# Cross attention mask added on TensorE as an identity product, with one plain minimum per head on VectorE

## The chip, the cores and the metric

The kernel runs on one core of a Trainium2 chip. The metric is the device time of one execution in microseconds. Before the change the median of three runs is 2112.86 us (2112.03 to 2113.81). One further execution was profiled; all rows come from it.

## The reference, cut to what matters

One decoder layer with layer norm behind each part: self attention, cross attention, and a mixture of eight experts in which each expert picks its tokens. There are 16 batches of 256 rows, width 512, 16 heads of 32. The change touches the masked scores of the cross attention:

```
energy = einsum('nqhd,nkhd->nhqk', q, k)          # q from x, k from the context
energy = where(mask == 0, -1e20, energy)
attn   = softmax(energy / sqrt(512), axis=3)
out    = einsum('nhqk,nkhd->nqhd', attn, v)
```

## The kernel before, in words

There are two phases. In the attention phase (up to about 1226 us) each batch goes through a self slot and a cross slot of 16 steps each, one head per step; the expert phase follows and is not touched.

All engines walk through the same list of slots, each with an order written out by hand. The loop variable `i` counts batches; the self slot of `i` works on batch `i`, the cross slot of `i` on batch `i - 1`. A head goes through these stages:

- TensorE, `scores` (L407): two products of 128 query rows by 256 keys into one PSUM bank, `head0` to `head3` in turn. The operands are in fp32r. The sign is turned, so that the maximum becomes a minimum. TensorE issues the scores two heads ahead: at step p it issues those of head p + 2, so those of the first two cross heads stand in the self slot.
- VectorE, `row_max` (L657): for each half one fused pass, which adds the mask tile (`maskb` for a cross head, `causal` for a self head), writes the sum back into the bank and keeps the running minimum in `nmax`. It is one head ahead.
- ScalarE, `exponentiate` (L838): two exponentials from the bank into `pr`, with the row sums.
- TensorE, `transpose_probs` (L420): four turning products (three for a self head) of `pr` against `ident`, back into the same bank.
- VectorE or ScalarE, `copy_probs` (L666, L847): the bank into `pt`.
- TensorE, `weigh` (L436): after every four heads, 16 products with the values; `spread_sums` (L445) brings the inverse sums into place.

Between these TensorE fills its steps with `fill_first` and `fill_second`: the projections (L492, L506, L459), the turning of rows (L467, L517) and the router's products (L526, L535). Copies of their results (L857, L861, L853) stand in ScalarE's queue between the exponentials.

The mask comes as int32 by DMA into `maskraw`. `convert_mask` (L720) on VectorE makes `maskb` from it, 1e20 where the mask is zero and 0 elsewhere, in bf16, one half at step 0 and one at step 4 of the self slot; it counts on `mask_done`. SyncE issues the loads and the stacking of the operands (`stack`, L346). GpSimd makes the constants at the start (L945 to L953) and counts them on `consts_pool`.

Of the kernel before, what the change touches and what calls it, by code (L numbers as in the profile page):

```python
# [15 lines left out]
BF16 = mybir.dt.bfloat16  # L16
I32 = mybir.dt.int32
ACT = mybir.ActivationFunctionType
ALU = mybir.AluOpType
AX = mybir.AxisListType  # L20

P = 128
B = 16
T = 256
TT = T // P
# [4 lines left out]
HG = P // HD  # L30
# [30 lines left out]
def parts(i):  # L61
    return {
        "self": within(i, 0, B), "cross": within(i, 1, B + 1), "post": within(i, 2, B + 2),
        "prep": within(i, 1, B + 1), "wo": within(i, 0, B), "qkv": within(i, -1, B - 1),
    }
# [51 lines left out]
def at(i, kind, h):  # L117


    if h < 0:  # L120
        i, kind, h = (i, "self", h + H) if kind == "cross" else (i - 1, "cross", h + H)
    elif h >= H:
        i, kind, h = (i, "cross", h - H) if kind == "self" else (i + 1, "self", h - H)
    return (i, kind, h) if parts(i)[kind] else None


def heads_before(i, kind, per=1):

    if isinstance(i, int):
        slots = sum(parts(j)[k] for j in range(FIRST, i) for k in ("self", "cross"))  # L130
        return (slots + (kind == "cross" and parts(i)["self"])) * (H // per)
    return i * (2 * H // per) - (H // per if kind == "self" else 0)


def on_act(kind, h):

    return h % 4 == 1 if kind == "cross" else (h % 2 == 1 or h in (2, 6))


def copies_by(act, i, kind, h):  # L140

    if isinstance(i, int):
        slots = {k: sum(parts(j)[k] for j in range(FIRST, i)) for k in ("self", "cross")}
        slots["self"] += kind == "cross" and parts(i)["self"]
    else:
        slots = {"self": i + (kind == "cross"), "cross": i - 1}
    each = {k: sum(on_act(k, j) == act for j in range(H)) for k in slots}
    return (slots["self"] * each["self"] + slots["cross"] * each["cross"]
            + sum(on_act(kind, j) == act for j in range(h + 1)))
# [8 lines left out]
def hold(eng, sem, n):  # L158


    if not isinstance(n, int):
        eng.compute_val(n)
        eng.wait_ge(sem, 1)
    wait(eng, sem, n)


def attention_phase(nc, io, x2_dram, acc_dram, lgt):
    ctx = ExitStack()
    with ctx:
        def sb(name, shape, dt=F32):  # L170
            return ctx.enter_context(nc.sbuf_tensor(name, shape, dt))

        def sem(name):
            return ctx.enter_context(nc.semaphore(name))
# [10 lines left out]
        bo = sb("bo", [P, D])  # L185
        bs = sb("bs", [P, 1])
        ident = sb("ident", [P, P])
        causal = sb("causal", [P, T], BF16)
        half = sb("half", [P, TT])

# [14 lines left out]
        maskb = sb("maskb", [P, TT, T], BF16)  # L205
# [7 lines left out]
        nmax = sb("nmax", [P, H, TT])  # L213
# [6 lines left out]
        hb = [ctx.enter_context(nc.psum_tensor(f"head{k}", [P, 512], F32)) for k in range(HG)]  # L220
# [7 lines left out]
        consts_pool = sem("consts_pool")  # L228
# [8 lines left out]
        pool_zero = sem("pool_zero")  # L237
# [7 lines left out]
        scored = sem("scored")  # L245
        maxed = sem("maxed")
# [20 lines left out]
        mask_done = sem("mask_done")  # L267
# [123 lines left out]

        @block.tensor
        def _(pe):
            pe.wait_ge(consts_pool, 5)

            def scores(i, kind, h):
                s = hb[h % HG]
                b = i if kind == "self" else i - 1
                if h < HG:
                    pe.wait_ge(stacked[kind][h], (b + 1) * 2 * HG * 16)  # L400
                four_back = (i, kind, h - HG) if h >= HG else at(i, kind, h - HG)
                if four_back:
                    act = on_act(*four_back[1:])
                    pe.wait_ge(copied[act], copies_by(act, *four_back))
                for t in range(TT):
                    w = P if kind == "self" and t == 0 else T
                    last = nc.tensor.matmul(s[:, t * T:t * T + w], qs[kind][:, h % HG, h // HG, t * P:(t + 1) * P],  # L407
                                            ks[kind][:, h % HG, h // HG, 0:w],
                                            start=t == 0, stop=True, skip_group_check=True)
                last.then_inc(scored, 1)  # L410

            def transpose_probs(i, kind, h):
# [203 lines left out]
            def slot(i, kind, filler):  # L616
                for p in range(H):
                    if at(i, kind, p + 2):
                        scores(*at(i, kind, p + 2))
                    if p % HG == 2 and at(i, kind, p - 3):  # L620
                        j, k, h = at(i, kind, p - 3)
                        spread_sums(j, k, h // HG)
                    if at(i, kind, p):
                        transpose_probs(i, kind, p)
                    filler(i, p)
                    if p % HG == 0 and at(i, kind, p - 1):
                        j, k, h = at(i, kind, p - 1)
                        weigh(j, k, h // HG)
# [9 lines left out]
        def _(dve):  # L638
# [9 lines left out]
            def row_max(i, kind, h):  # L648

                if kind == "self" and h == 0 and isinstance(i, int) and i == 0:  # L650
                    dve.wait_ge(consts_pool, 5)
                hold(dve, scored, heads_before(i, kind) + h + 1)
                for t in range(TT):
                    w = P if kind == "self" and t == 0 else T
                    blocked = maskb[:, t, :] if kind == "cross" else causal[:, T - w:T]
                    part = hb[h % HG][:, t * T:t * T + w]
                    last = nc.vector.tensor_tensor_reduce(out=part, in0=part, in1=blocked, scale=1.0, scalar=TOP,  # L657
                                                          op0=ALU.add, op1=ALU.min, accum_out=nmax[:, h, t:t + 1])
                last.then_inc(maxed, 1)
# [128 lines left out]
            def slot(i, kind, filler):  # L788
                for p in range(H):
                    if at(i, kind, p + 1):  # L790
                        row_max(*at(i, kind, p + 1))
                    if p % HG == 3 and at(i, kind, p - 4):
                        j, k, h = at(i, kind, p - 4)
                        normalize(j, k, h // HG)
                    if at(i, kind, p - 1) and not on_act(*at(i, kind, p - 1)[1:]):
                        copy_probs(*at(i, kind, p - 1))
                    if p % HG == 0 and at(i, kind, p - 1):
                        j, k, h = at(i, kind, p - 1)
                        invert(j, k, h // HG)
                    filler(i, p)  # L800
# [143 lines left out]
        def _(pool):  # L944
            nc.gpsimd.memset(bdraw, 0.0).then_inc(consts_pool, 1)  # L945
            nc.gpsimd.memset(ws[:], 0.0).then_inc(consts_pool, 1)
            nc.gpsimd.memset(bs[:], 0.0).then_inc(consts_pool, 1)
            nc.gpsimd.memset(ident[:], 0.0).then_inc(pool_zero, 1)
            nc.gpsimd.memset(causal[:], 0.0).then_inc(pool_zero, 1)
            pool.wait_ge(pool_zero, 2)  # L950
            nc.gpsimd.affine_select(out=ident[:], in_=ident[:], compare_op=ALU.not_equal, fill=1.0, base=0,
                                    pattern=[[-1, P]], channel_multiplier=1).then_inc(consts_pool, 1)
            nc.gpsimd.affine_select(out=causal[:, P:T], in_=causal[:, P:T], compare_op=ALU.is_ge, fill=CAUSAL, base=0,  # L953
                                    pattern=[[-1, P]], channel_multiplier=1).then_inc(consts_pool, 1)
# [713 lines left out]
def decoder_layer(nc, io, out):  # L1668
    x2_dram = nc.dram_tensor("x2_rows", [B, T, D], F32, kind="Internal").ap()
    acc_dram = nc.dram_tensor("acc_rows", [B, T, D], F32, kind="Internal").ap()  # L1670
    with nc.sbuf_tensor("lgt", [P, B, TT, E], F32) as lgt:
        attention_phase(nc, io, x2_dram, acc_dram, lgt)
        expert_phase(nc, io, x2_dram, acc_dram, lgt, out)
# [42 lines left out]
```

## Time and profile before

| what | value |
|---|---|
| median of three runs | 2112.86 us |
| profiled execution | 2108.79 us |
| its span, first to last instruction | 2107.1 us |
| TensorE busy | 1907.7 us, 91% |
| VectorE busy | 1310.2 us, 62% |
| ScalarE busy | 1098.9 us, 52% |
| GpSimd busy | 397.1 us, 19% |
| L657 with maskb, 128x256, 512 times | 206.5 us |
| L407 of cross heads, 128x256, 512 times | 130.9 us |

The busy times are shares of the whole span, both phases together. The ends of TensorE's products are modelled and products overlap one another, so its busy share is an upper view; the time from the start of one row to the start of the next tells what a product costs. For VectorE too the next instruction may begin before the one ahead ends.

### The profile page before, as it was taken

The page shows a single profiled execution, that of the slowest core. Times are in us where ns is not written, and L with a number is a line of the kernel's source. Part 1 is how long each engine was busy: PE and PEld are TensorE (multiplying, and loading weights), DVE is VectorE, ACT ScalarE, POOL GpSimd, SP SyncE. Part 2 cuts the span into 40 slices and gives each one's busy share as a digit, 9 for nine tenths or more (in the row PEclk, how much of TensorE's full clock was granted, in tenths as well). Part 3 has the DMA queues.
Part 4 walks back from the last instruction along what each step waited for, and adds up shares of the span by engine and source line. Part 5 has one row for each costly group of instructions (what it writes and reads, how often), then busy time and mean ns, then how long its engine had stood idle before and what let it go on. Part 6 is the DMA issues. An engine that isn't in the chain of part 4 may idle for free. (4 is left out here: it accounts for less than half of the span.)

```text
span 2107.1 us, 41930 instructions
## 1 busy us (share of the span) xinstructions
PE 1907.7 (91%) x12543; PEld 1442.6 (68%) x12543; DVE 1310.2 (62%) x4030; ACT 1098.9 (52%) x3113; POOL 397.1 (19%) x486
## 2 busy tenths in 40 slices
PE   4889999999999999999999741799999999999995
PEld 3676777677667767766776521687888878787884
DVE  2567777777777777777767668445344443535366
ACT  2576666666656766666676430344434343444441
POOL 1112122122212221221221130001102111111143
PEclk8999999999999999999999875899999999999998
DMA  7456665756665666657566430124143332324184
GB/s 206 111 143 151 166 166 140 172 140 164 153 159 150 152 155 158 164 150 163 140 158 166 103 127 20 61 99 146 66 139 124 120 125 100 105 100 144 64 280 180
DMA packets 103997, 291.22 MB, mean 138 GB/s; under 512 B 22336, under 2 KB 28608, under 8 KB 95296
## 3 DMA queue, kind: packets, MB, share of 16 engines
q1 hardware_dynamic: 96640, 272.06, 47.7%
q0 software_dynamic: 7232, 17.83, 3.2%
q8 instruction: 38, 0.62, 0.1%
q14 instruction: 87, 0.71, 0.1%
HBM read 122.03 MB, written 33.55 MB: 74 GB/s over the span
## 5 line engine op out<-in xcount | busy, mean ns | idle before, releaser
L838 ACT ACTIVATE pr<-head,nmax 128x256 f32<-128x256 f32 (+1 forms) x1024 | 452.5, 456 | 180.7 <-DVE nmax L657 178.6
L420 PE MATMUL head<-ident,pr 128*128 128x128 f32 x1792 | 288.0, 278 | 42.7 <-ACT pr L838 42.2
L1557 ACT ACTIVATE h<-h,b1t 128x512 f32<-128x512 f32 x128 | 88.1, 688 | 401.1 <-PE h L1313 399.3
L1444 DVE TENSOR_TENSOR h_lo<-h,h_hi 128x512 fp32r<-128x512 f32 x128 | 88.7, 693 | 329.0 <-ACT h_hi L1561 329.0
L666 DVE COPY pt<-head 128x512 f32<-128x512 f32 (+1 forms) x288 | 184.6, 641 | 119.4 <-PE outT L436 118.1
L420 PEld LDWEIGHTS head<-ident,pr 128*128 128x128 f32 x1792 | 203.6, 140 | 67.3 <-ACT pr L838 64.4
L657 DVE CUSTOM_DVE_ANT_0 head<-head,maskb 128x256 f32<-128x256 f32 x512 | 206.5, 445 | 27.4 <-PE head L407 26.3
L838 ACT ACTIVATION_READ_ACCUMULATOR pr<-head,nmax 128x1 f32 x1024 | 215.8, 211 | 0.0
L1283 PE MATMUL y<-w_hi,h_hi 128*128 128x512 f32 x512 | 205.6, 402 | 0.5
L657 DVE CUSTOM_DVE_ANT_0 head<-head,causal 128x128 f32<-128x128 f32 (+1 forms) x512 | 172.2, 378 | 51.3 <-PE head L407 35.8
L1313 PE MATMUL h<-fxt_hi,w_hi 128*128 128x512 f32 x512 | 199.9, 390 | 1.4 <-DVE fxt_lo L1433 1.4
L1283 PE MATMUL y<-w_hi,h_lo 128*128 128x512 f32 x512 | 199.7, 390 | 0.0
L1283 PE MATMUL y<-w_lo,h_hi 128*128 128x512 f32 x512 | 199.5, 390 | 0.0
L1313 PE MATMUL h<-fxt_lo,w_hi 128*128 128x512 f32 x512 | 199.2, 389 | 0.0
L1313 PE MATMUL h<-fxt_hi,w_lo 128*128 128x512 f32 x512 | 199.2, 389 | 0.0
L407 PE MATMUL head<-ks_self,qs_self 128*128 128x128 f32 (+1 forms) x512 | 173.2, 420 | 16.0 <-DMA ks_self<-kp_lo 16.0
L968 POOL COPY rspread<-rinv 128x256 f32<-128x256 f32 x128 | 53.2, 416 | 622.2 <-DVE rinv L670 622.1
L407 PEld LDWEIGHTS head<-ks_self,qs_self 128*128 128x128 f32 x512 | 89.6, 191 | 115.3 <-issue 87.8
L847 ACT COPY pt<-head 128x384 f32<-128x384 f32 (+1 forms) x224 | 115.8, 517 | 64.8 <-PE head L420 64.3
L657 DVE DVE_READ_ACCUMULATOR2_ANT nmax<- 128x1 f32 x1024 | 143.6, 140 | 0.0
L407 PE MATMUL head<-ks_cross,qs_cross 128*128 128x256 f32 x512 | 130.9, 337 | 6.8 <-DMA qs_cross<-xt_lo 6.7
L506 PE MATMUL fill<-wv,xtf 128*128 128x512 f32 x256 | 133.2, 605 | 0.0
(224 smaller groups left out, 3988.1 us busy)
## 6 DMA issues: line engine op xcount, KB each, us to landing
w1raw<-in_w SPq DMA_DIRECT2D x32, 1024.0 KB, 5.7
w2raw<-in_w SPq DMA_DIRECT2D x32, 1024.0 KB, 4.8
qs_self<-qp_hi SPq DMA_DIRECT2D x128, 128.0 KB, 2.4
qs_self<-qp_lo SPq DMA_DIRECT2D x128, 128.0 KB, 2.4
ks_self<-kp_hi SPq DMA_DIRECT2D x128, 128.0 KB, 2.4
ks_self<-kp_lo SPq DMA_DIRECT2D x128, 128.0 KB, 2.4
ks_cross<-kp_hi SPq DMA_DIRECT2D x128, 128.0 KB, 2.4
ks_cross<-kp_lo SPq DMA_DIRECT2D x128, 128.0 KB, 2.4
```

The lines of the kernel that those rows point to most:

```text
L407: last = nc.tensor.matmul(s[:, t * T:t * T + w], qs[kind][:, h % HG, h // HG, t * P:(t + 1) * P], ks[kind][:, h % HG, h // HG, 0:w], start ...
L420: last = nc.tensor.transpose(hb[h % HG][:, col:col + P], pr[h % 2][:, t * T + k * P:t * T + (k + 1) * P], ident[:])
L506: last = nc.tensor.matmul(ps[:, :], xtf[:, c, t * P:(t + 1) * P], wv[:, c, :], start=c == 0, stop=c == C - 1)
L657: last = nc.vector.tensor_tensor_reduce(out=part, in0=part, in1=blocked, scale=1.0, scalar=TOP, op0=ALU.add, op1=ALU.min, accum_out=nmax[: ...
L666: nc.vector.tensor_copy(pt[h % HG][:, 0:w], hb[h % HG][:, 0:w]).then_inc(copied[False], 1)
L838: last = nc.scalar.activation(pr[h % 2][:, t * T:t * T + w], hb[h % HG][:, t * T:t * T + w], ACT.Exp, scale=-1.0, bias=nmax[:, h, t:t + 1] ...
L847: nc.scalar.copy(pt[h % HG][:, 0:w], hb[h % HG][:, 0:w]).then_inc(copied[True], 1)
L968: nc.gpsimd.tensor_copy(rspread[:, :, :].rearrange("p t (h d) -> p (t h) d", d=HD), rinv[:, g, :, :].rearrange("p t h -> p (t h)").unsquee ...
L1283: last = nc.tensor.matmul(yp[s][:, :], hp[k][a][:, s * P:(s + 1) * P], w2[g % 2][x][:, m, :], start=f == 0 and n == 0, stop=f == FC - 1 an ...
L1313: last = nc.tensor.matmul(hps[k][:, :], w1[g % 2][a][:, c, m * P:(m + 1) * P], xt[x][:, c, :], start=c == 0 and n == 0, stop=c == C - 1 an ...
L1444: nc.vector.tensor_tensor(hp[f % 2][1][:], h[:, :], hp[f % 2][0][:].bitcast(F32), ALU.subtract).then_inc(h_split, 1)
L1557: nc.scalar.activation(h[:, :], hps[f % 2][:, :], ACT.Gelu_apprx_tanh, bias=b1t[:, e, f:f + 1]).then_inc(gelu, 1)
```

## The change

TensorE first puts the whole mask into the bank of a cross head: one product of the bf16 identity `identb` with `maskb` as 512 columns. The two score products then add to it. VectorE takes one plain minimum over both halves and writes nothing back. Self heads are as before. TensorE waits for `mask_done` ahead of cross head 0, and GpSimd makes `identb` at the start.

```diff
             def scores(i, kind, h):
...
+                if kind == "cross":
+                    if h == 0:
+                        pe.wait_ge(mask_done, i * TT)
+                    nc.tensor.matmul(s[:, :], identb[:], maskb[:, :, :].rearrange("p t k -> p (t k)"),
+                                     start=True, stop=False, skip_group_check=True)
                 for t in range(TT):
                     w = P if kind == "self" and t == 0 else T
                     last = nc.tensor.matmul(s[:, t * T:t * T + w], qs[kind][:, h % HG, h // HG, t * P:(t + 1) * P],
                                             ks[kind][:, h % HG, h // HG, 0:w],
-                                            start=t == 0, stop=True, skip_group_check=True)
+                                            start=kind == "self" and t == 0, stop=True, skip_group_check=True)
...
             def row_max(i, kind, h):
...
+                if kind == "cross":
+                    dve.wait_ge(scored, heads_before(i, kind) + h + 1)
+                    nc.vector.tensor_reduce(nmax[:, h, :], hb[h % HG][:, :].rearrange("p (t k) -> p t k", t=TT), AX.X,
+                                            ALU.min).then_inc(maxed, 1)
+                    return
                 hold(dve, scored, heads_before(i, kind) + h + 1)
                 for t in range(TT):
-                    w = P if kind == "self" and t == 0 else T
-                    blocked = maskb[:, t, :] if kind == "cross" else causal[:, T - w:T]
+                    w = P if t == 0 else T
+                    blocked = causal[:, T - w:T]
...
+            nc.gpsimd.memset(identb[:], 0.0).then_inc(pool_zero, 1)
             nc.gpsimd.memset(causal[:], 0.0).then_inc(pool_zero, 1)
-            pool.wait_ge(pool_zero, 2)
+            pool.wait_ge(pool_zero, 3)
+            nc.gpsimd.affine_select(out=identb[:], in_=identb[:], compare_op=ALU.not_equal, fill=1.0, base=0,
+                                    pattern=[[-1, P]], channel_multiplier=1).then_inc(consts_pool, 1)
```

## Rows read from the trace of the kernel before

**Rows 1.** The head of the page: span, busy times, granted clock in 40 slices

```profile
span 2107.1 us, 41930 instructions
...
PE 1907.7 (91%) x12543; PEld 1442.6 (68%) x12543; DVE 1310.2 (62%) x4030; ACT 1098.9 (52%) x3113; POOL 397.1 (19%) x486
...
PEclk8999999999999999999999875899999999999998
```

**Rows 2.** Table by stretches: start:end length, then PE, PEld, DVE, ACT, POOL busy

```profile
565.67:602.70 37.03, 36.28 (x302) 29.09 (x300) 28.32 (x101) 24.59 (x83) 11.46 (x13) 1.00 0.56 145
602.70:638.72 36.02, 33.74 (x222) 21.75 (x221) 25.80 (x98) 23.08 (x86) 4.41 (x10) 1.00 0.72 164
```

**Rows 3.** TensorE's waits, cross slot 565.67 to 602.70: total, times, longest

```profile
PE head L420 <- ACT pr L838: 0.7, 3, 0.3
```

**Rows 4.** Prices on TensorE, chain of waits and timeline: start, length, what

```profile
1383.72 2.72 PE h L1313 x12
...
1309.69 8.33 PE cp L1270 x128
...
573.88 0.41 PE L407 MATMUL head<-ks_cross,qs_cross 128*128 128x256 f32 x2
574.12 0.38 PE L445 MATMUL outT<-ident,rspread 128*128 128x128 f32 x2
```

**Rows 5.** Timeline of TensorE, early in the cross slot

```profile
567.75 0.48 PE L407 MATMUL head<-ks_cross,qs_cross 128*128 128x256 f32 x2
568.46 0.55 PE L420 MATMUL head<-ident,pr 128*128 128x128 f32 x3 [0.22 <-ACT pr L838]
...
569.20 0.48 PE L407 MATMUL head<-ks_cross,qs_cross 128*128 128x256 f32 x2
569.86 0.66 PE L420 MATMUL head<-ident,pr 128*128 128x128 f32 x4 [0.18 <-ACT pr L838]
...
571.67 0.50 PE L407 MATMUL head<-ks_cross,qs_cross 128*128 128x256 f32 x2
572.01 0.49 PE L420 MATMUL head<-ident,pr 128*128 128x128 f32 x3
```

**Rows 6.** Timeline of TensorE and ScalarE, late in the cross slot

```profile
594.62 0.80 PE L407 MATMUL head<-ks_cross,qs_cross 128*128 128x256 f32 x2
595.76 0.66 PE L420 MATMUL head<-ident,pr 128*128 128x128 f32 x4 [0.34 <-ACT pr L838]
...
597.57 0.80 PE L407 MATMUL head<-ks_cross,qs_cross 128*128 128x256 f32 x2
598.21 0.49 PE L420 MATMUL head<-ident,pr 128*128 128x128 f32 x3
...
594.19 0.59 ACT L857 CAST kp_hi<-fill 128x512 fp32r<-128x512 f32 x1
594.67 0.49 ACT L838 ACTIVATE pr<-head,nmax 128x256 f32<-128x256 f32 x1
```

**Rows 7.** Timeline of VectorE, and its group of the one wide reduction

```profile
600.74 0.69 DVE L666 COPY pt<-head 128x512 f32<-128x512 f32 x1 [0.49 <-PE outT L436]
601.34 0.68 DVE L700 SCALAR_TENSOR_TENSOR x<-x,fill 128x512 f32<-128x512 f32 x1
601.94 0.42 DVE L657 CUSTOM_DVE_ANT_0 head<-head,maskb 128x256 f32<-128x256 f32 x1
...
602.66 0.14 DVE L657 DVE_READ_ACCUMULATOR2_ANT nmax<- 128x1 f32 x1
...
L1345 DVE TENSOR_REDUCE rmax<-lgt 128x32 f32<-128x256 f32 x1 | 0.4, 420 | 0.0
```

**Rows 8.** TensorE's waits in the last two cross slots, 1144 to 1226

```profile
PE head L407 <- DMA qs_cross<-xt_lo: 6.7, 3, 3.7
PE head L420 <- ACT pr L838: 3.9, 6, 1.2
```

**Rows 9.** Timeline of TensorE, its first product

```profile
13.42 1.09 PE L467 MATMUL fill<-ident,xln 128*128 128x128 f32 x4 [13.42 <-DVE xln L686]
```

More of the change, by code:

```diff
@@ L187, in attention_phase @@
         ident = sb("ident", [P, P])
+        identb = sb("identb", [P, P], BF16)
         causal = sb("causal", [P, T], BF16)
@@ L393, in _ @@
         def _(pe):
-            pe.wait_ge(consts_pool, 5)
+            pe.wait_ge(consts_pool, 6)
             def scores(i, kind, h):
@@ L650, in row_max @@
                 if kind == "self" and h == 0 and isinstance(i, int) and i == 0:
-                    dve.wait_ge(consts_pool, 5)
+                    dve.wait_ge(consts_pool, 6)
+                if kind == "cross":
[3 more added lines that the diff above has]
+                    return
                 hold(dve, scored, heads_before(i, kind) + h + 1)
                 for t in range(TT):
-                    w = P if kind == "self" and t == 0 else T
-                    blocked = maskb[:, t, :] if kind == "cross" else causal[:, T - w:T]
+                    w = P if t == 0 else T
+                    blocked = causal[:, T - w:T]
                     part = hb[h % HG][:, t * T:t * T + w]
```

## The prediction

> **What bounds the kernel now.** I read the head of the page first. TensorE is busy 1907.7 of 2107.1 us, and its digits of granted clock stand at 9 (the rows show 1.0, its 2.4 GHz level) through the attention phase [rows 1]. A busy share is only a hint, since TensorE's ends are modelled, so the question is whether anything but TensorE's own stream sets the pace where the change is made. That is the cross slot (16 heads, from the first cross score to the first self score), of which there are 16, one per batch.
>
> The table by stretches gives one steady batch: a cross slot of 37.03 us and a self slot of 36.02 us, a period of 73.05 us [rows 2]. In the cross slot TensorE is busy 36.28 us, VectorE 28.32, ScalarE 24.59. The list of waits of TensorE for that slot has one row: 0.7 us in three waits, all for ScalarE's exponentials; none for VectorE, none for a DMA [rows 3]. So in a cross slot TensorE's instruction stream is the clock, and the time of VectorE, which the change shortens, lies beside it. Of the 16 cross slots, 14 are of this steady kind (the next one has the same three waits); the last two have little filler work and are looser [rows 8]. The expert phase behind them is untouched.
>
> **The change, part by part.** The sum is made against the profiled execution, 2108.79 us, of which the span is 2107.1 and 1.7 lies around it; the median of the runs shown, 2112.86, is 4.1 us more, and I carry that difference over at the end.
>
> 1. *Added on TensorE: one product of 128x512 bf16 ahead of each cross head's two score products,* 16 x 16 = 256 in all. No bank-wide bf16 product is in the trace. The nearest row is that of the same number of columns in fp32r: 12 of them, each with its own weights, take 2.72 us, 0.227 each [rows 4]. A product of 256 columns with its load takes half of that (two scores in 574.12 - 573.88 = 0.24) [rows 4], so columns are what is paid. I take 0.227. Upper end: its identity load is not hidden; 128 bf16 loads with 5 columns each take 8.33 us, 0.065 each [rows 4], so 0.292. Lower end: bf16 columns pass at twice the pace of fp32r, which no row shows, and 512 cost what 256 do, 0.12. Gross per cross slot: 16 x 0.227 = 3.63 us.
> The Trainium skill ("TensorE: Matmul & The Clock Gate", Back-to-back issue gap) says that a sustained stream of bf16 load and product pairs of 512 columns comes to about 131 ns each, against 216 ns for the lone gap. The row of 0.227 speaks for the second figure; by the first the gross would be 16 x 0.131 = 2.10 us a slot, which is close to my lower end, and it is told as a rival below.
>
> 2. *Loads that hide.* Where the scores follow the 128*32 products or a fresh wait, they take 0.34 us (571.67 to 572.01) instead of 0.24 [rows 5, 4]: the load of the query weights is open by 0.10. With the mask product ahead, that load lies beside it, and the shorter bf16 load is open instead. That is so at about five heads of 16. I take half, 0.25 us a slot; ends 0 and 0.5.
>
> 3. *Waits that are filled.* The extra columns come between a head's scores and its turning, so they fill the waits for exponentials.
> First two waits: from the scores at 567.75 to the turning at 568.46 is 0.71, from those at 569.20 to 569.86 is 0.66, where the undisturbed gap is 0.34 (571.67 to 572.01) [rows 5]. So 0.37 + 0.32, and about 0.03 for the slower restart: 0.72. ScalarE is working off a queue there that does not wait for the mask products. Three of these (heads 0, 1, 2) come before or between, 3 x 0.227 = 0.68, and all of it goes into the hole.
> Third wait: 594.62 to 595.76 is 1.14, against 0.64 for the same sequence at 597.57 to 598.21, so 0.50 is lost [rows 6]. The exponential that it waits for (594.67) stands in ScalarE's queue behind the copy of kp_hi (594.19) and the copy of the spread sums, and those are released by TensorE itself [rows 6]. Only the one mask product that comes after that release fills the hole: 0.23 back.
> VectorE's quicker maximum does not help here, as the exponential is not waiting for it.
>
> 4. *Removed and added on VectorE.* Two fused passes of a cross head run from 601.94 to 602.66, 0.72 us, where the read of the last accumulator begins (0.14 long, beside the next instruction), so the result is there 0.86 after the start [rows 7]. They become one minimum over 128x512 from PSUM. No minimum of that size is in the trace. A reduction of 256 elements takes 0.420 us, twice that is 0.84 and the upper end; the lower is those 0.42 once; a copy of 512 from PSUM takes 0.69 (begun at 600.74), and the next instruction begins 0.60 after it [rows 7]. The copy is nearest in size and source, so I take 0.69, and 0.60 of VectorE's time. That saves 0.12 of occupancy and 0.17 of latency per head: 2 us of VectorE per slot, beside TensorE, hence nothing on the path. If the cover were gone (VectorE as the clock) it would be worth 256 x 0.12 to 256 x 0.17, 31 to 44 us; at 0.84 the minimum would cost what the passes do, also nothing.
>
> 5. *Moved: the wait on the mask.* TensorE now waits for mask_done before cross head 0, at the 14th step of the self slot; the conversion is done at that slot's step 4 on VectorE, ten heads earlier. Behind the waiting instruction would stand all of TensorE, but no release is near: nothing. The wait of the next conversion (for scored) is on the count, which is reached no earlier relative to the stream. No DMA is added. The stacking DMAs of the self operands are issued from the last projections to the next slot; these lie before five or six mask products, so they get 1 us more time, not less, and they show in no wait now [rows 3].
>
> 6. *Start.* Two GpSimd instructions for the bf16 identity (about 0.3 us by the neighbours) ahead of a TensorE whose first product is at 13.42 and is released by VectorE [rows 9]. Nothing; with no cover, 0.5 us.
>
> *The sum.* A steady slot: 3.63 - 0.68 - 0.23 - 0.25 = 2.47 us. Fourteen: 34.6. In the last two slots TensorE waits 3.9 us for exponentials and 6.7 for operands by DMA [rows 8]; mask products fill what stands behind them in the queue, and of 2 x 3.63 I take that two thirds vanish: +2.4. Together +37.0: 2145.8 for an execution like the profiled one, 2149.9 as a median. Forecast: 2150, slower by 1.8%.
>
> With both ends: lowest, 16 x 0.12 = 1.92, less 0.36, 0.12 and 0.25, is 1.19 a slot, 14 x 1.19 + 1 = +18, 2131. Highest, 16 x 0.292 = 4.67, less 0.72 and 0.29, is 3.66, 14 x 3.66 + 4 = +55, 2168.
>
> **The rivals.**
> *Nothing is filled.* The waits move along with the stream (ScalarE's backlog slips as its own inputs from TensorE slip), and every mask product counts: 256 x 0.227 = +58, 2171. For it: in the third hole that is mostly so already. Against: at the first two ScalarE runs without a pause. With open loads and partial filling the same region is reached.
> *A cheaper product.* 512 bf16 columns at the cost of 256 in fp32r: +18, 2131, as above. Against it stands that 12 products of 512 columns need 2.72 us; for it only that the operand is half as wide.
> By the skill's 131 ns (same section) it would be 2.10 - 0.39 - 0.13 - 0.25 = 1.33 a slot, an estimate of +20, 2133.
> *The head chain is the real clock, and it gets faster.* If each cross head's turn were set by score, maximum, exponential, turning, then each would gain 0.17 us of latency and the mask product would lie in idle time: 256 x 0.17 = 43.5, 2069. It decides from the point where TensorE idles over 0.23 us at every head. The trace shows three waits in 16 heads, of 0.7 us in all [rows 2, 3]; only the last slot comes near.
> *VectorE becomes the bound.* The wide minimum could be far slower than a copy. If it cost 1.5 us, VectorE would need 28.3 - 16 x 0.72 + 16 x 1.5 = 40.8 us in a slot in which TensorE needs 39.5 to 40.7: +1 to 2 us on top of the above and new waits at each head, some 2180 to 2190. Against: the reduction of 256 elements takes 0.420 us [rows 7], far from that pace.
> *The self slots absorb it too.* TensorE idles 36.02 - 33.74 = 2.3 us there [rows 2]. Were that to vanish, 0.2 us a batch would remain, +2: no change. But these holes begin heads after the last mask product, and what releases them moves with TensorE.
>
> **How the numbers follow.** Forecast 62%, with a range of its own of 2136 to 2163; nothing filled or loads open 21%; cheaper product 6%; VectorE the bound 3%; chain the clock 5%; absorbed 3%. What a measurement of this kernel can tell from no change is about 0.2%, 4 us. So slower 0.92, within 0.2% 0.03, faster 0.05. The range that holds 8 in 10 leaves out the faster and the absorbed case, the slow VectorE and the outer half of the cheap product: 2128 to 2173.
>
> **What would show it.** A steady cross slot of about 39.5 us and a self slot as before. The mask product's line with some 0.22 us between it and the scores. The two waits early in the cross slot gone, the third halved. VectorE's time at the maximum down from 0.72 to 0.60 a head, and ScalarE waiting more. The forecast is wrong if the steady cross slot grows by less than 1.5 us or more than 3.7, or if the self slot moves by over half a microsecond.

## The result and the profile after

The changed kernel takes 2138.82 us (median of 4 runs, 2136.11 to 2141.77) against 2112.45 us before: ratio 1.0125, 95% interval 1.0110 to 1.0141, so 23 to 30 us slower. The forecast was 2150 in a range of 2128 to 2173. The profiled execution took 2139.95 us, its span is 2138.2.

The head of the page after, the costliest group of VectorE that is new, and the row of VectorE's instruction queue:

```profile
span 2138.2 us, 41423 instructions
...
PE 1952.5 (91%) x12709; PEld 1478.0 (69%) x12799; DVE 1272.8 (60%) x3262; ACT 1097.7 (51%) x3113; POOL 392.4 (18%) x488
...
PEclk8999999999999999999999985799999999999998
...
q14 instruction: 35, 0.29, 0.0%
...
L660 DVE TENSOR_REDUCE nmax<-head 128x2 f32<-128x512 f32 x256 | 175.3, 685 | 44.1 <-PE head L413 43.4
```

TensorE has 45 us more work and VectorE 37 us less [rows 1]. The new minimum takes 685 ns, what was assumed. TensorE's granted clock is 1.00 in the steady slots before and after (the number behind the busy times in the rows below). The last but one row did not seem to matter at first; it decides a part of the story below.

The table by stretches, the steady cross slot and self slot that answer to [rows 2] (behind the five busy times stand the granted clock, the DMA share and GB/s):

```profile
579.45:618.42 38.97, 38.85 (x311) 31.04 (x314) 26.06 (x53) 24.43 (x83) 11.30 (x13) 1.00 0.55 143
618.42:653.91 35.49, 33.78 (x223) 21.95 (x222) 25.70 (x96) 23.27 (x86) 4.53 (x10) 1.00 0.70 159
```

The cross slot went from 37.03 to 38.97 us, with TensorE idle for 0.1 us in place of 0.75. The self slot got shorter. Before, self slots wandered (35.6 to 36.05 us); after, they stand at 35.5. So I compare means over 12 batches, from the second cross slot's first score to the 14th's: (1074.74 - 202.41) / 12 = 72.69 us before, (1100.20 - 207.28) / 12 = 74.41 after. That is +1.72 us a batch, where the forecast had +2.47. By the same means the cross slot grew from 36.95 to 38.95 and the self slot shrank from 35.74 to 35.46. This period repeats far better than the total (three kernels below have 74.41 to 74.42), and the experiments are read by it.

TensorE's waits in these 12 batches, of the kernel before and of the changed one (total, times, longest):

```profile
PE head L420 <- ACT pr L838: 26.6, 68, 0.8
PE outT L436 <- DVE pt L666: 3.3, 9, 0.6
```

```profile
PE head L426 <- ACT pr L849: 18.6, 36, 0.8
```

The waits for exponentials lost 8.0 us, 0.67 a batch: about the 0.7 of [rows 3], as the steady cross slot after has no wait left, and what remains stands in the self slots. The waits for VectorE's copy of pt are gone, which no step of the forecast had foreseen.

TensorE's timeline after, early, in the middle and late in the cross slot; it answers to [rows 4, 5, 6]:

```profile
582.94 0.38 PE L409 MATMUL head<-maskb,identb 128*128 128x512 bf16 x1
582.97 0.59 PE L413 MATMUL head<-ks_cross,qs_cross 128*128 128x256 f32 x2
583.51 0.66 PE L426 MATMUL head<-ident,pr 128*128 128x128 f32 x4
...
587.66 0.39 PE L409 MATMUL head<-maskb,identb 128*128 128x512 bf16 x1
587.70 0.58 PE L413 MATMUL head<-ks_cross,qs_cross 128*128 128x256 f32 x2
588.12 0.38 PE L451 MATMUL outT<-ident,rspread 128*128 128x128 f32 x2
...
595.93 0.39 PE L409 MATMUL head<-maskb,identb 128*128 128x512 bf16 x1
595.96 0.59 PE L413 MATMUL head<-ks_cross,qs_cross 128*128 128x256 f32 x2
596.39 0.60 PE L426 MATMUL head<-ident,pr 128*128 128x128 f32 x4
...
610.41 0.38 PE L409 MATMUL head<-maskb,identb 128*128 128x512 bf16 x1
610.44 0.58 PE L413 MATMUL head<-ks_cross,qs_cross 128*128 128x256 f32 x2
611.15 0.66 PE L426 MATMUL head<-ident,pr 128*128 128x128 f32 x4
```

Of the 256 mask products 166 have a row of their own (12709 rows of TensorE against 12543); all 256 weight loads have one (12799), so a head without a mask row has its product all the same. The starts of score rows are no longer a good mark (0.03 us behind the mask product, as if both ran at once); the start of the next kind of row is. In mid stream, mask and scores take 588.12 - 587.66 = 0.46 us, the scores alone took 0.24 [rows 4]: the product costs 0.22. After the 128*32 products they take 596.39 - 595.93 = 0.46 too, but the scores alone took 0.34 there [rows 5]: it costs 0.12. Where a load was open, its whole 0.10 is hidden, not half. From the first cross score to the fourth head's there were 6.00 us before (565.67 to 571.67) and are 5.91 now (579.45 to 585.36), three mask products included.

Read so, the loss is explained, but not its size: something gave TensorE back some 0.4 us a batch in the self slots.

### The profile page after: what moved, and what is told of

The parts are those of the page before. It is cut to its first block and busy times, and to the rows that moved or that the text cites. A ratio compares the mean times of both kernels' runs of the same rounds, so it can differ in the third digit from the quotient of the medians.

```text
span 2138.2 us, 41423 instructions
## 1 busy us (share of the span) xinstructions
PE 1952.5 (91%) x12709; PEld 1478.0 (69%) x12799; DVE 1272.8 (60%) x3262; ACT 1097.7 (51%) x3113; POOL 392.4 (18%) x488
## 5 line engine op out<-in xcount | busy, mean ns | idle before, releaser
L660 DVE TENSOR_REDUCE nmax<-head 128x2 f32<-128x512 f32 x256 | 175.3, 685 | 44.1 <-PE head L413 43.4
L413 PE MATMUL head<-ks_self,qs_self 128*128 128x128 f32 (+1 forms) x512 | 177.6, 429 | 15.7 <-DMA ks_self<-kp_lo 15.7
L413 PE MATMUL head<-ks_cross,qs_cross 128*128 128x256 f32 x512 | 151.3, 377 | 3.8 <-DMA qs_cross<-xt_lo 3.8
L864 ACT COPY rsb<-outT 128x256 f32<-128x256 f32 x128 | 47.6, 372 | 163.3 <-PE outT L451 162.6
```

The lines of the kernel that those rows point to most:

```text
L660: nc.vector.tensor_reduce(nmax[:, h, :], hb[h % HG][:, :].rearrange("p (t k) -> p t k", t=TT), AX.X, ALU.min).then_inc(maxed, 1)
```

## The experiments

Each expectation stood before its run. The total is given with its ratio to the kernel before, measured beside it, and with the period.

**Product and minimum apart.** `e1_no_product` leaves the mask product out (the cross scores stay unmasked):

```diff
-                    nc.tensor.matmul(s[:, :], identb[:], maskb[:, :, :].rearrange("p t k -> p (t k)"),
-                                     start=True, stop=False, skip_group_check=True)
...
-                                            start=kind == "self" and t == 0, stop=True, skip_group_check=True)
+                                            start=t == 0, stop=True, skip_group_check=True)
```

> The changed kernel without the mask product: cross scores stay unmasked, VectorE takes the one plain minimum. My theory (TensorE's stream is the clock, VectorE's part is worth only the 0.25 us per batch by which its copies came late): 0 to 6 us below the kernel before, 2107 to 2112; VectorE busy about 8 us less. Rival 'the head chain is the clock': 0.17 us at each of 256 heads, 40 us below. Rival 'the plain minimum costs something': above the kernel before.

Measured: ratio 0.9981 (0.9971 to 0.9991), 4 us faster, 72.29 us a batch. The rival in which the head chain is the clock is out, as it wanted 40 us. The minimum side of the change is a gain of 0.40 us a batch (72.69 less 72.29), a little more than expected.

`e2_both` has the mask product and keeps the fused passes (the mask is added twice):

```diff
-                if kind == "cross":
-                    dve.wait_ge(scored, heads_before(i, kind) + h + 1)
-                    nc.vector.tensor_reduce(nmax[:, h, :], hb[h % HG][:, :].rearrange("p (t k) -> p t k", t=TT), AX.X,
-                                            ALU.min).then_inc(maxed, 1)
-                    return
...
-                    w = P if t == 0 else T
-                    blocked = causal[:, T - w:T]
+                    w = P if kind == "self" and t == 0 else T
+                    blocked = maskb[:, t, :] if kind == "cross" else causal[:, T - w:T]
```

> The mask product on TensorE and, as in the kernel before, the two fused passes on VectorE (the mask is added twice). It gives the product alone. My theory: the same steady cross slot as the changed kernel to 0.3 us, total 2138 to 2146. If part of the early and late holes was filled by VectorE being quicker and not by the columns, the waits for exponentials stay and it comes out above 2148.

Measured: ratio 1.0136 (1.0121 to 1.0151), 2143.44 us, 74.96 us a batch. The cross slots are as in the changed kernel (38.95 us); the waits for exponentials are filled without the quick minimum (18.6 us in its own 12 batches, 208.51 to 1108.04, which is the changed kernel's figure). So the columns fill the holes. But the self slots are long again (35.5 to 36.3) and these waits are back, from the list of TensorE's waits of that stretch:

```profile
PE outT L442 <- DVE pt L672: 5.4, 9, 0.7
```

**What a product costs once the holes are full.** `e3_twice` issues it twice:

```diff
                     nc.tensor.matmul(s[:, :], identb[:], maskb[:, :, :].rearrange("p t k -> p (t k)"),
                                      start=True, stop=False, skip_group_check=True)
+                    nc.tensor.matmul(s[:, :], identb[:], maskb[:, :, :].rearrange("p t k -> p (t k)"),
+                                     start=False, stop=False, skip_group_check=True)
```

> The mask product is issued twice per cross head, so a second 256 products are paid where the early holes are already filled. My theory: each costs 0.215 to 0.227 us of TensorE, +48 to +58 us on the changed kernel (2187 to 2197), a little less in the two loose slots. If the small price of the change comes from a cheap bf16 product (0.13 us or less) rather than from filled holes: +33 us or less (2172 or below).

Measured: ratio 1.0336 (1.0323 to 1.0349), 2185.32 us, 77.52 us a batch. The second set of 16 costs 77.52 - 74.41 = 3.11 us, 0.194 each, and the total rises by 45 to 46.5 us, a little under the expected 48. The pitch in its timeline:

```profile
605.84 0.39 PE L409 MATMUL head<-maskb,identb 128*128 128x512 bf16 x1
606.07 0.38 PE L411 MATMUL head<-maskb,identb 128*128 128x512 bf16 x1
```

0.23 us from the first to the second, and the whole group of mask and scores grew from 0.46 to 0.68 (605.84 to 606.52), so 0.22: the bf16 product is not cheap. That the mean is 0.194 fits what was left of the holes in the changed kernel: 0.28 us of the third (611.15 - 610.41 - 0.46) and 0.11 of an early one (583.51 - 582.94 - 0.46). 16 x 0.22 less these 0.39 is 3.13. The first set cost only 74.41 - 72.29 = 2.12, 0.13 each. So the holes and loads are what makes the change cheaper than its columns, and the rival of the cheap product is out. The 131 ns of the Trainium skill ("TensorE: Matmul & The Clock Gate", Back-to-back issue gap) are not what this stream pays.

**The load.** `e4_mask_last` puts the mask product behind the scores:

```diff
                                             ks[kind][:, h % HG, h // HG, 0:w],
-                                            start=kind == "self" and t == 0, stop=True, skip_group_check=True)
+                                            start=t == 0, stop=True, skip_group_check=True)
+                if kind == "cross":
+                    last = nc.tensor.matmul(s[:, :], identb[:], maskb[:, :, :].rearrange("p t k -> p (t k)"),
+                                            start=False, stop=True, skip_group_check=True)
                 last.then_inc(scored, 1)
```

> The mask product after the two score products instead of ahead of them; same work. If the load of the query weights hides beside a leading mask product (0.1 us at about five heads a slot), that is lost again: +6 to +10 us on the changed kernel (2145 to 2149). If the gain has nothing to do with the load: 2139 within 3 us. What would speak for a different cause: below the changed kernel.

Measured: ratio 1.0142 (1.0127 to 1.0158), 2144.93 us, 75.00 us a batch with equally calm self slots. By the period the leading place is worth 0.59 us a batch, about 8 us over 14; the totals (1.0142 against 1.0125, each with an interval of 0.0015 either way) can't tell 4 from 8. That the load is the cause is seen in its rows. Behind the 128*32 products:

```profile
598.94 0.50 PE L411 MATMUL head<-ks_cross,qs_cross 128*128 128x256 f32 x2
599.28 0.39 PE L415 MATMUL head<-maskb,identb 128*128 128x512 bf16 x1
599.51 0.60 PE L427 MATMUL head<-ident,pr 128*128 128x128 f32 x4
```

The scores take their 0.34 again and the group 0.57, where the changed kernel had 0.46; in mid stream both orders take 0.46 (590.57 to 591.03). Five or six heads at 0.11 make the 0.59.

**Which heads matter to VectorE.** The 0.4 to 0.55 us of the minimum were still open. My second theory was the late heads. `e8_plain_late` takes the minimum only at heads 12 to 15, `e9_plain_early` only at 0 to 11; all have the product.

```diff
-                if kind == "cross":
+                if kind == "cross" and h >= 12:        # e9: h < 12
```

> The mask product at every head, the plain minimum only at heads 12 to 15, the two fused passes at heads 0 to 11 (there the mask is added twice). With fused passes everywhere the steady batch took 74.96 us (mean of 12), with the plain minimum everywhere 74.41. New theory: the 0.55 comes from VectorE being late at the start of the self slot, so the last heads bring most of it: 74.4 to 74.6 a batch, and no wait of TensorE for VectorE's copies of pt. Rival: it is gained evenly over the slot: 74.8, and the waits for pt stay.

> The counterpart: plain minimum at heads 0 to 11, fused passes at 12 to 15, the mask product at every head. Theory of the late heads: 74.8 to 75.0 us a batch, waits for pt as with fused passes everywhere. Rival of the even gain: 74.55.

Measured: 2136.82 us (1.0114, 1.0095 to 1.0133) and 2137.12 us (1.0117, 1.0098 to 1.0137), both 74.42 us a batch, the changed kernel's own period, and neither waits for pt. The first result fits the late heads and refutes the even gain; the second refutes the late heads (74.8 to 75.0 was expected). Both theories have fallen: four late minima give all of it, and so do twelve early ones without the late four.

**Three heads and four.** `e5_first_three` has product and minimum at heads 0, 1, 2 only, `e10_four` at 0, 1, 2 and 13; at the others the kernel before.

```diff
-                if kind == "cross":
+                if kind == "cross" and h in (0, 1, 2):        # e10: (0, 1, 2, 13)
```

> Mask product and plain minimum only at cross heads 0, 1 and 2, which by my theory of filled holes cost nothing; the other heads as in the kernel before. Theory: the kernel before within 0.2% (2109 to 2115), the two early waits gone. Rival, that the holes are not filled by the columns: 48 products at 0.22 us, +10 us.

> As the one before with head 13 too, whose product should fall into the third wait. Theory: no cost for the fourth either, and VectorE gets 0.12 us ahead before the self slot, so 0 to 4 us below the kernel before. Rival: +3.5 us for 16 more products.

Measured: with three heads ratio 1.0051 (1.0031 to 1.0071), 2124.34 us, 73.52 a batch; with four 0.9976 (0.9966 to 0.9987), 2108.58 us, 72.34 a batch. The first is a miss: 2109 to 2115 was expected, and the rival of unfilled holes would have fitted it by its total. One head more makes it 16 us faster. But the cross slots are equal (36.87 and 36.88, no longer than before); the self slots differ, 36.85 to 35.48. VectorE's timeline at the start of a self slot, first with three heads, then with four:

```profile
611.61 0.68 DVE L678 COPY pt<-head 128x512 f32<-128x512 f32 x1
615.81 0.30 DVE L669 CUSTOM_DVE_ANT_0 head<-head,causal 128x128 f32<-128x128 f32 x1 [3.52 <-issue]
```

```profile
602.51 0.68 DVE L678 COPY pt<-head 128x512 f32<-128x512 f32 x1
603.28 0.30 DVE L669 CUSTOM_DVE_ANT_0 head<-head,causal 128x128 f32<-128x128 f32 x1
```

Between these two rows VectorE's loop over the batches jumps back. With three heads it stands still for 3.5 us, and TensorE's products with pt wait 1.5 us for what is late. The loop runs eleven times and jumps back ten times; the standstill is there at all ten, and not where the loop ends. The same place in the kernel before and in the changed one:

```profile
604.61 0.68 DVE L666 COPY pt<-head 128x512 f32<-128x512 f32 x1
607.88 0.30 DVE L657 CUSTOM_DVE_ANT_0 head<-head,causal 128x128 f32<-128x128 f32 x1 [2.59 <-PE head L407]
```

```profile
620.29 0.68 DVE L677 COPY pt<-head 128x512 f32<-128x512 f32 x1
621.10 0.30 DVE L668 CUSTOM_DVE_ANT_0 head<-head,causal 128x128 f32<-128x128 f32 x1
```

The trace puts the 2.59 us of the kernel before down to TensorE's scores. They had been there since about 605.2 (they begin at 604.44 and take 0.79). It was the instructions that were late. In all kernels with the standstill the instruction queue q14 moves 86 or 87 packets, in the others 35 or 36. The row of the kernel before (packets, MB, share), for the whole span and for 330 to 1030 us, which lies between the first and the last jump back:

```profile
q14 instruction: 87, 0.71, 0.1%
...
q14 instruction: 46, 0.38, 0.2%
```

The four other kernels with the standstill (two of them follow below) also move 46 packets in that stretch. The others move none, but for one packet in `e3_twice`, whose first jump back is only at 331: there the instructions of the whole loop stay where they are, and with the standstill part of them is fetched anew in every batch. One of these packets lands between 605.29 and 607.88, while VectorE stands still.

A fused head has three VectorE instructions more than a plain one. The position of the loop in VectorE's program, counted in instructions; waits for semaphores, which stand in the trace as records of their own, are left out in the first count and taken in in the last column but one (a fused head has four more by that count, and the loop of the kernel before 317):

| kernel | loop from, to | length | with the waits, from, to | standstill |
|---|---|---|---|---|
| before, both | 496, 763 | 267 | 546, 863 | 2.2 to 2.8 us |
| first three | 478, 736 | 258 | 528, 833 | 3.3 to 3.6 us |
| four; plain late | 472, 727 | 255 | 522, 823 | none |
| plain early | 424, 655 | 231 | 474, 743 | none |
| changed; no product; twice; mask last | 400, 619 | 219 | 451, 704 | none |

**Length or place of the loop.** `e11_pad_two` and `e12_pad_three` are the changed kernel with two or three tiny memsets behind each minimum:

```diff
+        spare = sb("spare", [P, 48], BF16)
...
                                             ALU.min).then_inc(maxed, 1)
+                    for n in range(2):        # e12: 3
+                        nc.vector.memset(spare[:, 2 * h + n:2 * h + n + 1], 0.0)
                     return
```

> The changed kernel with two tiny memsets (128x1) on VectorE behind each plain minimum. VectorE's loop over the batches then has 251 instructions (219 in the changed kernel, 267 in the kernel before). New theory: VectorE stands still for 2 to 3.5 us at its jump back when the loop is longer than a limit between 255 (no standstill with four products) and 258 (standstill with three). So none here: 74.4 us a batch, the changed kernel's time within 2 us. Rival, VectorE's busy time decides: 32 memsets at 0.06 are 1.9 us of it, +0.3 us a batch and copies of pt late.

> The same with three memsets a head: the loop has 267 instructions and lies where it lies in the kernel before. Theory of the loop's length: a standstill of 2 to 3 us of VectorE at each jump back in the loop (11 batches), instruction packets of VectorE's queue up from 35 to some 87, up to +0.6 us a batch. Rival of busy time: only a step as small as that from none to two memsets, and no standstill.

Measured: two memsets (464 to 715, with the waits 514 to 799) 2132.30 us, ratio 1.0093 (1.0077 to 1.0108), 74.08 a batch, no standstill, 36 packets, and 4.5 us below the lower end of what was expected; three (496 to 763, with the waits 546 to 847) 2136.59 us, 1.0114 (1.0098 to 1.0129), 74.51 a batch, 87 packets, and

```profile
616.59 0.68 DVE L680 COPY pt<-head 128x512 f32<-128x512 f32 x1
620.01 0.30 DVE L671 CUSTOM_DVE_ANT_0 head<-head,causal 128x128 f32<-128x128 f32 x1 [2.74 <-PE head L414]
```

So the standstill comes and goes with the instructions, whatever they do, and costs 0.43 us a batch here, 0.41 of it in the self slots. VectorE's busy time is out as the cause: with two memsets a head, 32 of 59 ns a batch, the self slots stay at 35.4 us, and the third adds only 1.8 us to VectorE's busy time of the whole kernel (1277.4 to 1279.2; the memsets overlap the minimum ahead of them) and brings the standstill at once. Why both kernels have shorter cross slots than the changed one is told at the end.

`e13_four_shifted` leaves the loop of the four heads as it is and puts 24 memsets ahead of it, at VectorE's start (into a tile `spare` as above). `e14_three_short` takes the product, and with it the mask, from head 13 of the four:

```diff
             nc.vector.memset(half[:], -0.5).then_inc(consts_dve, 1)
+            for n in range(24):
+                nc.vector.memset(spare[:, n:n + 1], 0.0)
```

```diff
-                if kind == "cross" and h in (0, 1, 2):
+                if kind == "cross" and h in (0, 1, 2, 13):        # in row_max alone, scores keeps (0, 1, 2)
```

> The kernel with products at heads 0, 1, 2 and 13 (loop of 255 instructions at positions 472 to 727) with 24 memsets at VectorE's start, where it waits for x: the loop is as long, but at 496 to 751. If the length decides: no standstill, 2108 as without the shift. If it is where the loop lies against the blocks in which instructions are fetched (one between 727 and 736): a standstill, 2120 or more.

> Products at heads 0, 1 and 2; head 13 has the plain minimum without a product, so its scores stay unmasked. Loop of 255 instructions. It parts head 13's product from the loop's length. Theory: 2108 within 2 us, as with the four products, so the product into the third wait is free and the 12 us between three and four products are the loop's length alone. Rival, that head 13's product gives the gain by its timing: 2115 or more.

Measured: `e14_three_short` 2108.20 us, ratio 0.9983 (0.9972 to 0.9994), 72.34 a batch, the period of the four. So head 13's product in the third hole is free, and the difference between three and four heads is VectorE's loop. `e13_four_shifted` 2112.37 us, ratio 0.9999 (0.9990 to 1.0008), 72.57 a batch, 86 packets, and the standstill is there at all jumps back, with the same 255 instructions:

```profile
607.37 0.68 DVE L681 COPY pt<-head 128x512 f32<-128x512 f32 x1
610.65 0.30 DVE L672 CUSTOM_DVE_ANT_0 head<-head,causal 128x128 f32<-128x128 f32 x1 [2.61 <-PE head L415]
```

By the total neither expectation was met (2108 or 2120 and more): the self slots are 0.52 us longer than with four heads (35.98 against 35.46), the cross slots 0.30 shorter for the reason told at the end. The standstill itself decides it. So my theory of the length falls and the rival holds: what decides is where the loop lies. All kernels whose loop ends at 727 or before have no standstill, all whose loop ends at 736 or behind have it; with the waits counted, 823 and 833. The Trainium skill ("Runtime: NRT & Kernel Launch", Instruction fetch mechanics) says that instructions are held in two blocks of 256 and that a taken branch whose target is in neither forces a fetch before execution goes on. The packets and the standstill agree. An estimate from these 256 and the counts with the waits: two adjacent blocks that end between 823 and 833 begin between 311 and 321. Then every loop without a standstill (451 to 823 at the widest) lies inside the two, and every loop with it reaches into a third. Where the borders of the blocks lie, no run here shows.

The faster kernel of the study is `e10_four`, 5 us under the kernel before (3 to 7). Its gain is mostly that of the loop's place, not of the mask on TensorE: the self slots are 0.28 us shorter than before, the cross slots 0.07.

## Why the prediction was right, and where it missed

The direction, the bound and the range held. The rise measured is 26.4 us, the forecast 37, of a steady batch 1.72 and 2.47. Of the prediction's own signs of being wrong one was just touched: the self slot shown moved by 0.53 us (36.02 to 35.49), over the half microsecond, and the mean of 12 by 0.28. That was a step gone wrong, the last but one of these:

- *TensorE's stream is the clock in the cross slots*: right. Removing the product changes the period by 2.12 us, adding it again by 3.11.
- *Price 0.227*: 0.22 in mid stream (587.66 to 588.12 less 0.24), 0.23 between two of them. A batch: 16 x 0.222 = 3.55 instead of 3.63, 0.08 less.
- *Loads that hide, 0.25*: mis-sized. The open load vanishes wholly, 0.12 net cost instead of 0.22 at such a head, and the other order costs 0.59 a batch. 0.34 less.
- *Waits that are filled, 0.68 and 0.23*: right in place and size. Early, 3 x 0.222 = 0.67 went in and the stretch got 0.09 shorter, of which 0.10 is one hidden load; late, from the turning of head 10 to that of head 11, 593.72 to 595.76 before and 609.11 to 611.15 after, 2.04 both times. What is left of the 2.12 after price and loads is 3.55 - 0.59 - 2.12 = 0.84; the rows give 0.67 early and 0.50 - 0.28 = 0.22 late, 0.89 together; the forecast had 0.91.
- *VectorE's saving is off the path, worth nothing*: this step failed, though not by the rival's way. The latency of the minimum brought nothing; four of them do what 16 do, and memsets in their place undo it. The 48 instructions fewer moved VectorE's loop, its standstill of 2.2 to 2.6 us at the jump back went away, and with it what it cost TensorE now and then: 72.69 - 72.29 = 0.40 us a batch. I had read the two passes' durations in the rows of VectorE, and not the 2.59 us ahead of the first pass of a self slot, which the list of waits hid behind TensorE's name.
- *Loose last slots, +2.4*: from the first score of the last but one to the last score, 77.31 us before (1144.17 to 1221.48) and 76.73 after (1171.93 to 1248.66), -0.6. There everything is filled.

The terms 3.55 - 0.59 - 0.84 - 0.40 make 1.72, but they must, as the 0.84 is what the others leave; the check on it is the 0.89 read from the rows. That the total lay only 10.6 us under the forecast is no proof of each step: three of them made the change too dear (price 0.08, loads 0.34, VectorE 0.40 a batch) and one too cheap (waits 0.07). Over 14 batches the miss is 14 x 0.75 = 10.5 us, and 3 more in the last slots; the sum of 14 x 1.72 - 0.6 = 23.5 lies at the lower end of the measured interval. The last few microseconds are placed in part. In the two profiles the first product of all begins at 13.42 and 14.09. From the last cross score to the expert phase there are 25.5 us before (1221.48 to 1246.95) and 27.5 after (1248.66 to 1276.17), with no line of it changed. That is TensorE's granted clock: over the stretch with the 16 products of the last output projection (1228.14 to 1239.10, and 1256.09 to 1269.16) it is 0.99 before and 0.84 after, and the products take 7.13 and 9.24 us. In `e4_mask_last` and `e10_four` they take 7.13 again, so this does not belong to the change.

## What to carry to other kernels

Where one engine's stream sets the pace, work moved onto it is paid by its own pitch less the holes that lie between it and its next wait; go through the holes one by one and ask whether what releases each is released by that same engine. Here two early holes took three products for nothing, and the third took one. And when an edit changes the number of instructions in a long hardware loop, look at the first row behind the jump back and at the packets of the instruction queue, since a gain or loss there has nothing to do with the edit's purpose.

## What the runs showed of the hardware that was not expected

VectorE's loop over the batches stood still for 2.1 to 3.6 us at its jump back depending on its place in the program, with 255 instructions at 496 to 751, but not at 472 to 727 (with the waits counted, 301 at 546 to 847, but not at 522 to 823). The trace gave the time to a semaphore that had long been reached, or to "issue".

The three kernels with the tile `spare` (48 bf16 elements in each partition) have cross slots 0.3 us shorter than their counterparts: 36.57 against 36.88 with four heads, 38.64 against 38.94 in the changed kernel. The projections are what runs faster, first to last start of twelve, in the kernel with the tile (`e13_four_shifted`):

```profile
648.18 0.37 PE L500 MATMUL fill<-xt_hi,wq_hi 128*128 128x256 f32 x1
...
649.52 0.28 PE L500 MATMUL fill<-xt_hi,wq_lo 128*128 128x256 f32 x1
```

and without it (`e14_three_short`):

```profile
643.57 0.37 PE L499 MATMUL fill<-xt_hi,wq_hi 128*128 128x256 f32 x1
...
644.97 0.28 PE L499 MATMUL fill<-xt_hi,wq_lo 128*128 128x256 f32 x1
```

1.34 us against 1.40. The tile moves all that is allocated behind it; that the addresses are the cause was not tested. The shorter cross slots are worth about 5 us in 16 slots, and they are why `e13_four_shifted` is not slower than the kernel before in spite of its standstill, and why `e11_pad_two` is 7 us under the changed kernel.
